# Paired heads in the row-maximum scores of eight batches, a reordered load queue, scales computed on ScalarE and merged last exponent scores

### What is the reference?

```python
def _L0_xattn_ref(q, k, v, Wc, bc):              # q = layernorm(x), k = v = ctx_512
    qh = q.reshape(b, s, 4, 4, 16).transpose(0, 2, 3, 1, 4)
    kh = k.reshape(b, s, 4, 16).transpose(0, 2, 1, 3)
    vh = v.reshape(b, s, 4, 16).transpose(0, 2, 1, 3)
    scores = jnp.einsum('bghsd,bgtd->bghst', qh, kh) / 4
    probs = jax.nn.softmax(scores, axis=-1)
    out = jnp.einsum('bghst,bgtd->bghsd', probs, vh)
    return out.transpose(0, 3, 1, 2, 4).reshape(b, s, 256) @ Wc.T + bc

def _L0_ffn_ref(x, W1, b1, W2, b2, s_act1, s_act2):
    x_q = fake_quant(x, s1, -8, 7)               # s1 = s_act1, s2 = s_act2
    sw1 = max(abs(W1)) / 7                       # W1_q, W2_q: 4-bit, b1_q, b2_q: 32-bit
    h = jnp.einsum('bsd,fd->bsf', x_q, W1_q) + b1_q
    h_q = fake_quant(relu(h), s2, 0, 15)
    return jnp.einsum('bsf,df->bsd', h_q, W2_q) + b2_q

x = x + _L0_xattn_ref(_layernorm(x), ctx_512, ctx_512, Wc, bc)
x = x + _L0_ffn_ref(_layernorm(x), W1, b1, W2, b2, s_act1, s_act2)
```

### What does the change do?

For batches 8 to 15, Q is laid out with two heads of 16 in each block of 32 columns. Two transposes take the place of four, and ScalarE's copy fills only the even slots of QT. A second key tensor KP, 1 MB, loaded in two parts, holds the keys once in rows 0 to 15 (for the first head) and once in rows 16 to 31 (for the second), so that one matmul with 256 columns gives the maximum scores of two heads. The exponent scores still need each head in rows 0 to 15, so four DMAs per batch on SyncE's queue move the odd heads to the odd slots.

In the front, the broadcast of the projection bias BC and X of batches 8 to 11 are queued before the maxima of batch 0, and V of batches 0 to 3 after them. The transposes of Q of batches 1 and 2 go ahead of the second half of the scores of the batch before.

Three small multiplications for the scales of the sums leave VectorE and become four ScalarE activations after the first scaled piece of W1. The VectorE quantisations of periods 9 and 11 go ahead of the first row maximum. For batches 14 and 15, the exponent scores of all four groups are issued at once, in place of two halves with FFN or attention work between.

```diff
--- before.py
+++ after.py
@@ -3,7 +3,7 @@
 from contextlib import ExitStack
-def xattn_ffn(nc, x, kt, v1, wct, bc, w1t, b1, w2t, b2, s_act1, s_act2, out):
+def xattn_ffn(nc, x, kt, kp, v1, wct, bc, w1t, b1, w2t, b2, s_act1, s_act2, out):
     f32, bf16 = mybir.dt.float32, mybir.dt.bfloat16
     ALU, ACT, AX = mybir.AluOpType, mybir.ActivationFunctionType, mybir.AxisListType
@@ -20,6 +20,7 @@
     FIRST = [0, 4, 8, 12, 14, NB]
     NG = len(FIRST) - 1
     RING = 4
+    PAIRED = 8
     EPS = 1e-5
     MAGIC = 1.5 * 2.0 ** 23
@@ -39,7 +40,13 @@
         X = sb("X", [S, NB, D], f32)
         KT = sb("KT", [128, NB, S], f32)
+        KP = sb("KP", [128, NB - PAIRED, 2, S], f32)
         V1 = sb("V1", [S, NB, G, 32], f32)
         Q = sb("Q", [S, RING, HG, G, 32], f32)
@@ -128,6 +135,8 @@
         def chunk(chunks, b):
             return next(c for c, (i, j) in enumerate(chunks) if i <= b < j)
+        shifted = [sem(f"shifted{i}") for i in range(RING)]
+        kp_in = [sem("kp_in0"), sem("kp_in1")]
         x_in = [sem(f"x_in{c}") for c in range(len(CX))]
         kt_in = [sem(f"kt_in{c}") for c in range(len(CK))]
         v_in = [sem(f"v_in{c}") for c in range(len(CV))]
@@ -150,6 +159,7 @@
         h_done, relu_done, hm_done = sem("h_done"), sem("relu_done"), sem("hm_done")
         o_done, res_done = sem("o_done"), sem("res_done")
         amax_done, amt_done, mx_done, mxb_done, amb_done = (sem(n) for n in ("amax_done", "amt_done", "mx_done", "mxb_done", "amb_done"))
+        sw_done, ss_done, ch_done = sem("sw_done"), sem("ss_done"), sem("ch_done")
         scales, wm_done, wq_done, warm_done = sem("scales"), sem("wm_done"), sem("wq_done"), sem("warm_done")
         cs_done, tot_done, cor_done, bias_steps = sem("cs_done"), sem("tot_done"), sem("cor_done"), sem("bias_steps")
         one_zeroed, ones_ready, b2_zeroed, amx_zeroed = (sem(n) for n in ("one_zeroed", "ones_ready", "b2_zeroed", "amx_zeroed"))
@@ -216,6 +226,11 @@
         def heads(t, b):
+            if b >= PAIRED:
+                if t is Q:
+                    return Q[:, b % RING, 0:HG // 2, :, :]
+                return X[:, b, :].rearrange("p (g j e) -> p j g e", g=G, j=HG // 2)
             if t is Q:
                 return Q[:, b % RING, :, :, 0:HD]
             return X[:, b, :].rearrange("p (g h d) -> p h g d", g=G, h=HG)
@@ -247,11 +262,20 @@
                 a, b = CV[c]
                 sp.dma_start(V1[:, a:b, :, :], v1[:, a:b, :, :]).then_inc(v_in[c], 16)
+            def load_pairs(c, a, b):
+                sp.dma_start(KP[:, a - PAIRED:b - PAIRED, :, :], kp[:, a - PAIRED:b - PAIRED, :, :]).then_inc(kp_in[c], 16)
+            def shift(b):
+                r = b % RING
+                sp.wait_ge(qts_done, b + 1)
+                for g in range(G):
+                    sp.dma_start(QT[32 * g:32 * g + HD, r, 1::2, :], QT[32 * g + HD:32 * g + 32, r, 0::2, :]).then_inc(shifted[r], 16)
             def loads(p):
                 if p == 0:
-                    sp.dma_start(BC[:, :], bc.rearrange("(a n) -> a n", a=1).to_broadcast([S, D])).then_inc(bc_in, 16)
-                    load_x(4)
+                    load_v(0)
                 if p == 1:
                     load_k(2)
                     load_x(5)
@@ -261,21 +285,29 @@
                     load_v(1)
                 if p == 3:
                     load_k(3)
+                if p == 4:
+                    load_pairs(0, PAIRED, 12)
                 if p == 5:
                     load_v(2)
+                if p == 6:
+                    load_pairs(1, 12, NB)
             load_x(0)
             load_k(0)
             load_x(1)
             load_x(2)
             load_k(1)
             load_x(3)
-            load_v(0)
+            sp.dma_start(BC[:, :], bc.rearrange("(a n) -> a n", a=1).to_broadcast([S, D])).then_inc(bc_in, 16)
+            load_x(4)
             def maxima(b):
                 r = b % RING
                 sp.wait_ge(nmt_done, b + 1)
+                if b >= PAIRED:
+                    sp.wait_ge(shifted[r], 16 * G * ((b - PAIRED) // RING + 1))
                 for q in range(3 if b == 0 else 4):
                     sp.dma_start(QT[HD::32, r, :, 32 * q:32 * q + 32], NMT[32 * q:32 * q + G * HG, b % 2, :]).then_inc(nm_row[r], 16)
@@ -287,6 +319,8 @@
             for p in range(NB):
                 maxima(p)
                 loads(p)
+                if PAIRED <= p + 1 < NB:
+                    shift(p + 1)
                 for k in UNITS[p]:
                     store(k)
             for k in range(4, NB):
@@ -336,7 +370,7 @@
                 for k in steps:
                     if k == 0:
                         pool.wait_ge(bias_in, 32)
-                        pool.wait_ge(scales, 8)
+                        pool.wait_ge(scales, 5)
                         pool.tensor_tensor(B1, B1, SC[:, RSS:RSS + 1].to_broadcast(list(B1.shape)), ALU.mult).then_inc(bias_steps, 1)
                     if k == 1:
                         pool.tensor_tensor(B2, B2, SC[:, RSS + 1:RSS + 2].to_broadcast(list(B2.shape)), ALU.mult).then_inc(bias_steps, 1)
@@ -353,6 +387,7 @@
                     if k == 7:
                         pool.tensor_scalar(B, B, 2.0 ** 31, -2.0 ** 31, ALU.min, ALU.max).then_inc(bias_steps, 1)
                     if k == 8:
+                        pool.wait_ge(ch_done, 1)
                         pool.tensor_tensor(B1, B1, SC[:, CH:CH + 1].to_broadcast(list(B1.shape)), ALU.mult).then_inc(bias_steps, 1)
                     pool.wait_ge(bias_steps, k + 1)
@@ -477,10 +512,8 @@
                 small(vec.reciprocal(SC[:, RMX:RMX + 2], AMAX[:, :]), 3)
                 vec.tensor_scalar(SC[:, RMX:RMX + 2], SC[:, RMX:RMX + 2], QMAX, 1.0, ALU.mult, ALU.mult).then_inc(scales, 1)
-            def scales_of_sums():
-                small(vec.tensor_scalar(SC[:, SW:SW + 2], AMAX[:, :], 1.0 / QMAX, 1.0, ALU.mult, ALU.mult), 5)
-                small(vec.tensor_tensor(SC[:, SS:SS + 2], SA[:, :], SC[:, SW:SW + 2], ALU.mult), 6)
-                vec.tensor_tensor(SC[:, CH:CH + 1], SC[:, SS:SS + 1], SC[:, RSA + 1:RSA + 2], ALU.mult).then_inc(scales, 1)
+            def one_over_scales():
+                dve.wait_ge(ss_done, 2)
                 vec.reciprocal(SC[:, RSS:RSS + 2], SC[:, SS:SS + 2]).then_inc(scales, 1)
             def total():
@@ -557,9 +590,9 @@
             FIRST_PAIR = {9: 0, 11: 6}
             LAST_PAIR = {9: 2, 10: 4, 13: 8, 14: 10, 15: 12}
             for p in range(NB):
-                row_max(p, 0)
                 if p in FIRST_PAIR:
                     quantise(FIRST_PAIR[p])
+                row_max(p, 0)
                 if p == 2:
                     for w, c in SEARCH[p][:3]:
                         abs_max(w, c)
@@ -585,7 +618,7 @@
                     vec.tensor_tensor(SC[:, S1SQ:S1SQ + 1], SA[:, 0:1], SA[:, 0:1], ALU.mult).then_inc(square_ready, 1)
                     vec.reciprocal(SC[:, RSA:RSA + 2], SA[:, :]).then_inc(scales, 1)
                 if p == 5:
-                    scales_of_sums()
+                    one_over_scales()
                 if p == 9:
                     total()
@@ -634,7 +667,10 @@
             def q_out(b):
                 act.wait_ge(qt_done, b + 1)
                 wait(act, sexp_done, 2 * (b - RING) + 2)
-                sc.copy(QT[:, b % RING, :, :], P_QT[:, :].rearrange("p (h s) -> p h s", h=HG)).then_inc(qts_done, 1)
+                if b < PAIRED:
+                    sc.copy(QT[:, b % RING, :, :], P_QT[:, :].rearrange("p (h s) -> p h s", h=HG)).then_inc(qts_done, 1)
+                else:
+                    sc.copy(QT[:, b % RING, 0::2, :], P_QT[:, 0:2 * S].rearrange("p (j s) -> p j s", j=HG // 2)).then_inc(qts_done, 1)
             def sums1(a, b):
                 for c, (first, _) in enumerate(CX):
@@ -673,6 +709,15 @@
                 t = W1R[:, :, c * FW:(c + 1) * FW] if w == 0 else W2R[:, c * SW_:(c + 1) * SW_, :]
                 sc.activation(t, t, ACT.Identity, bias=MAG[:, 0:1],
                               scale=SC[:, RMX + w:RMX + w + 1]).then_inc(wm_done, 1)
+            def scales_of_sums():
+                sc.activation(SC[:, SW:SW + 2], AMAX[:, :], ACT.Copy, scale=1.0 / QMAX).then_inc(sw_done, 1)
+                act.wait_ge(sw_done, 1)
+                for w in range(2):
+                    sc.activation(SC[:, SS + w:SS + w + 1], SC[:, SW + w:SW + w + 1], ACT.Copy, scale=SA[:, w:w + 1]).then_inc(ss_done, 1)
+                act.wait_ge(ss_done, 2)
+                sc.activation(SC[:, CH:CH + 1], SC[:, SS:SS + 1], ACT.Copy, scale=SC[:, RSA + 1:RSA + 2]).then_inc(ch_done, 1)
             def load_w1(c):
                 act.dma_start(W1R[:, :, 2 * c * FW:2 * (c + 1) * FW], w1t[:, :, 2 * c * FW:2 * (c + 1) * FW]).then_inc(w_in[0][c], 16)
@@ -713,8 +758,9 @@
                     first_maxima()
                 if p == 1:
                     act.dma_start(WCT[:, :, :], wct).then_inc(wct_in, 16)
-                if p in (1, 2):
-                    load_w2(p - 1)
```

(52 more changed lines are left out.)

### Where does the old version spend its time?

One profiled execution on the slowest core, in us unless ns is written; L12 is line 12 of the kernel. 1 busy time (PEld: TensorE's weight loads), 2 busy tenths in 40 slices (PEclk: granted clock), 3 DMA queues, 4 the chain that ended last, 5 costly groups with the idle time before them and its releaser, 6 DMA issues.

```text
span 142.4 us, 3484 instructions
## 1 busy us (share of the span) xinstructions
PE 126.5 (89%) x1188; PEld 79.7 (56%) x1188; DVE 115.2 (81%) x232; ACT 89.8 (63%) x152; POOL 84.8 (60%) x189
## 2 busy tenths in 40 slices
PE   7999929878876899998998999999999999999691
PEld 2476525546535475645574775748453535777470
DVE  4488968999899998799799997999999467864253
ACT  4136637929583979877595476556677575667660
POOL 3571199999998688888878572343528161680000
PEclk9999999999999999999999999999999999999999
DMA  3993886140005000000000010100100101111213
GB/s 107 299 275 115 263 328 207 9 143 14 1 1 153 2 1 7 1 1 1 6 1 2 3 43 2 44 25 14 33 13 5 37 0 41 35 50 62 74 44 111
DMA packets 7928, 9.15 MB, mean 64 GB/s; under 512 B 3171, under 2 KB 5862, under 8 KB 7910
## 3 DMA queue, kind: packets, MB, share of 16 engines
q1 hardware_dynamic: 5868, 6.56, 14.4%
q10 hardware_dynamic: 2042, 2.37, 5.7%
HBM read 6.69 MB, written 2.10 MB: 62 GB/s over the span
## 4 chain that ended last, share of the span: by engine, by line
PE 54%; DVE 19%; issue 8%; ACT 6%; POOL 5%; DMA 3%; SPq 1%; POOLq 0%; DVEq 0%; ACTq 0%
PE P_S L766 9%; PE P_PJ L833 7%; PE P_S L771 7%; DVE NMAX L496 7%; PE P_AT L820 6%; PE P_H L867 5%; PE P_AT L877 5%; DMA QT<-NMT 3%; PE P_PJ L919 3%; PE P_QT L761 3%; PE P_S L877 3%; DVE AS L519 2%; PE P_QT L867 2%; DVE HM L538 2%; DVE ON L523 2%
## 5 line engine op out<-in xcount | busy, mean ns | idle before, releaser
L632 ACT ACTIVATE PR<-P_S 128x1024 f32<-128x1024 f32 x32 | 32.7, 1022 | 17.7 <-PE P_S L771 17.5
L496 DVE TENSOR_REDUCE NMAX<-P_S 128x8 f32<-128x1024 f32 x32 | 38.5, 1209 | 5.5 <-PE P_S L766 5.3
L771 PE MATMUL P_S<-QT,KT 32*128 32x512 f32 x128 | 36.1, 637 | 6.7 <-DVE NMAX L496 4.0
L766 PE MATMUL P_S<-KT,QT 32*128 32x128 f32 x512 | 36.0, 282 | 0.5 <-ACT QT L637 0.5
L766 PEld LDWEIGHTS P_S<-KT,QT 32*128 32x128 f32 x512 | 30.5, 186 | 2.2 <-ACT QT L637 2.0
L667 ACT ACTIVATE HF<-P_H,B,SC 128x512 f32<-128x512 f32 (+1 forms) x24 | 16.9, 706 | 11.4 <-PE P_H L867 11.1
L771 PEld LDWEIGHTS P_S<-QT,KT 32*128 32x128 f32 x128 | 9.9, 183 | 20.3 <-issue 16.9
L378 POOL TENSOR_SCALAR VE<-MV,SC 128x1 f32<-128x1 f32 x16 | 6.2, 384 | 22.6 <-DVE MV L514 21.8
L833 PE MATMUL P_PJ<-WCT,ONT 128*128 128x256 f32 x64 | 17.2, 392 | 1.5 <-DVE ONT L529 1.5
L538 DVE TENSOR_SCALAR HM<-HF 128x1024 f32<-128x1024 f32 (+2 forms) x22 | 12.4, 568 | 7.2 <-ACT HF L667 3.9
L820 PE MATMUL P_AT<-PR,V 128*32 128x512 f32 x128 | 17.0, 604 | 0.1
(11 more groups left out here) (114 smaller groups left out, 202.6 us busy)
## 6 DMA issues: line engine op xcount, KB each, us to landing
out_x<-X SPq DMA_DIRECT2D x16, 128.0 KB, 1.8
X<-in_x SPq DMA_DIRECT2D x3, 512.0 KB, 5.3
W1R<-in_w1t ACTq DMA_DIRECT2D x2, 512.0 KB, 5.8
W2R<-in_w2t ACTq DMA_DIRECT2D x2, 512.0 KB, 5.5
QT<-NMT SPq DMA_DIRECT2D x63, 2.0 KB
V<-in_v SPq DMA_DIRECT2D x2, 256.0 KB, 4.7
KT<-in_kt SPq DMA_DIRECT2D x1, 512.0 KB, 3.7
V<-in_v SPq DMA_DIRECT2D x1, 512.0 KB, 3.8
```

The source lines that it names most:

```text
L496: vec.tensor_reduce(NMAX[:, b % 2, 2 * HG * j:2 * HG * (j + 1)].rearrange("p (g h) -> p g h", h=HG), P_S[:, 2 * j:2 * j + 2, :].rearrange( ...
L632: sc.activation(PR[:, b % 2, 2 * j:2 * j + 2, :], P_S[:, 2 * j:2 * j + 2, :], ACT.Exp).then_inc(pr_done, 1)
L766: return mm(P_S[:, g, hh * S:(hh + 1) * S], QT[rows, b % RING, hh, :], KT[rows, b, :], start=True, stop=True, tile_position=(32 * g, 0))
L771: return mm(P_S[:, g, :], KT[rows, b, :], QT[rows, b % RING, :, :].rearrange("p h s -> p (h s)"), start=True, stop=True, tile_position=(32 ...
```

### How fast was the old version?

| quantity | value |
|---|---|
| median of 3 runs | 144.87 us (144.73 to 146.46) |
| the profiled execution's own time | 144.25 us |
| its span in the profile | 142.4 us |
| PE busy | 126.5 us (89%), 1188 instructions |
| weight loads (PEld) busy | 79.7 us (56%) |
| DVE busy | 115.2 us (81%) |
| ACT busy | 89.8 us (63%) |
| POOL busy | 84.8 us (60%) |
| chain that ended last | PE 54%, DVE 19%, issue 8%, ACT 6%, POOL 5%, DMA 3% |
| L766, maximum scores, x512 | 36.0 us busy, mean 282 ns |
| L771, exponent scores, x128 | 36.1 us busy, mean 637 ns |
| L761, transposes of Q, x64 | 10.3 us busy, mean 283 ns |
| DMA QT<-NMT, x63 on SyncE's queue | 2.0 KB each |

### What happened to the run time?

The kernel now needs 3.2% less time.

The changed kernel takes 140.72 us (median of 4 runs, 140.15 to 141.02), the kernel before 144.97 us beside it (144.73 to 146.46). The ratio is 0.968, with a 95% interval of 0.961 to 0.975. The profiled execution took 140.15 us, its span is 138.4 us, against 142.4 us before.

The account below looks back on a forecast made before the run. TensorE was taken to bound the kernel from period 8, VectorE close behind. Gains of 1.7 + 1.6 + 0.6 + 0.3 = 4.2 us turn 144.87 into 140.7 us, range 138.0 to 143.6.

Parts of the forecast that it names:

- Pairing keeps the columns: Scores from period 8 on: half the maximum matmuls but equal columns, freeing about 0.05 us a half, 0.1 us a period.
- two transposes less: Transposes of Q from period 8 on: two fewer save half of 0.44 us, 0.22 us a period.
- Over eight periods the prediction counted 1.7 us: Periods from 8 on: 0.3 us a period, 2.4 us over eight batches, 1.7 counted because some periods start waiting for VectorE.
- That VectorE, busy for 6.24 of 6.60 us, would cap the gain: Periods from 8 on: at most about 0.36 us a period can be won before VectorE takes over from TensorE.
- Exponent scores of four groups in the time of two: Last two batches: four groups in different row groups take about 1.1 us in place of two times 1.06 us.
- 1.6 us for the two last batches: Last two batches: 1.0 us gained for each; with TensorE on the chain, 1.6 of the 2.0 us counted.
- 0.6 us for the scale multiplications taken off VectorE in period 5: Period 5, VectorE on the chain: small scale operations leaving it save 0.54 us and waits around, some 0.6 us.
- 0.3 us in the front: Front: the wait for batch 1's rows (4.75 us of DMA) stays; earlier BC and transposes give perhaps 0.3 us.
- The strongest way to the slower side: SyncE's queue, nine issues a period for five: late maxima lose half a microsecond in eight periods; about 146.5 us.

### Why the total came out right and several of its terms did not

The prediction said 140.7 us and 140.72 us was measured. The 4.25 us between the medians have no single cause; the two largest parts are 1.4 us of TensorE's clock and 1.2 us of the pairing of heads.

The pairing: added alone to the kernel before it made the ratio 0.992 (0.988 to 0.996), and the stretch from the first ReLU of period 8 to the last row maximum took 43.9 to 44.6 us in nine traces with paired heads and 45.4 and 45.5 us in two without. Taken out of the changed kernel alone it brought the longer stretch back (45.43 us), but not a longer total (140.71 us). So the gain of the stretch is shown, and in the total only on top of the kernel before.

The exponent scores of the last two batches at once give 0.7 to 0.8 us: with them undone the stretch behind the last row maximum went from 37.2 back to 37.9 us, and the total from 140.93 to 141.41 us, within the spread.

What is left at full clock, 2.65 - 1.2 - 0.7 = about 0.7 us, lies by difference in the front half, shared by the loads, the transposes and the edits of period 5, none of which is measurable in the total by itself. The two traces put 1.9 us there; the one of before is of a run 0.7 us above its median at full clock, and the difference is not explained.

A further 1.4 us (144.97 - 143.58) goes to TensorE's granted clock, which fell in 14 of 27 runs of the kernel before (median 145.2 us, against 143.58 us at full clock) and in none of eight runs of the changed one. The clocks of the four runs behind the 144.97 us are not recorded; all four lie above the slowest run at full clock (144.29 us). The last 0.2 us is the median of four runs (140.72) against that of eight (140.93).

Step by step:

- Pairing keeps the columns and so frees only 0.05 us for each half of the scores; two transposes less save 0.22 us. Right: a half went from 1.10 to 1.07 us, the transposes from 0.44 to 0.22 us, a period from 6.64 to 6.31 us. With the pairing taken out of the changed kernel the period was 6.64 us again. Over eight periods the prediction counted 1.7 us; measured are 1.2 us, because only the three periods behind the second row maximum of period 12 have the full 0.33 us each (18.95 against 19.93 us together). Ahead of them the chain passes again and again through VectorE's row maxima: from the second row maximum of period 8 to that of period 11 it takes 21.01 us after and 21.53 us before, and the 0.5 us are lost again in the next period (6.31 against 5.78 us). With the pairing alone that period kept its 5.79 us; the new order of VectorE's quantisations is not what loses it, as two kernels that have it, with the three scale multiplications on VectorE again, took 5.89 and 5.90 us there. The six with them on ScalarE and the heads paired took 6.30 to 6.32 us. Why the scales move that period is open.
- That VectorE, busy for 6.24 of 6.60 us, would cap the gain: right as a mechanism; it is busy for 6.10 of 6.31 us now, and in periods 8 to 11 the chain goes through it.
- Exponent scores of four groups in the time of two, since they lie in different row groups: right, 1.07 us for eight instructions against 1.06 us for four. The Trainium skill says, in "TensorEngine Tiling (Array Packing)", section Key Properties, that tiles operate independently and can run matmuls in parallel; this trace agrees.
- 1.6 us for the two last batches: mis-sized, 0.7 us. The prediction priced a removed piece of TensorE's work by its length and did not ask what TensorE did next. In batch 14 the second half had filled a wait for ScalarE's activation of YT (1.12 us); with it gone TensorE waits 1.2 us there. Only behind batch 15 did it give something, until VectorE's division became the chain.
- 0.6 us for the scale multiplications taken off VectorE in period 5, where VectorE was on the chain: wrong in two ways that do not cancel. On the spot the edits gained 1.6 us by the first row maximum of period 6, more than counted, as the two small VectorE multiplications had lasted 0.53 and 0.55 us and TensorE's order had cost 0.6 us besides. At the end, each undone alone cost nothing: 140.34 us with the multiplications on VectorE again, 140.20 us with the transpose of the weight maximum ahead of the attention again, both below the 140.93 us of the changed kernel. Both together cost 0.1 us by the medians and 0.6 us by the trace. The step that failed is that VectorE would stay on the chain: in the changed kernel the chain lies on GpSimd from 27.5 to 56.9 us, up to the bias that the first ReLU waits for, and GpSimd's share of the chain rose from 5% to 20%. With the multiplications on VectorE again it is 2%. A saving ahead of a stretch that has another limit is not carried through it.
- 0.3 us in the front for the earlier load of the bias BC and the earlier transposes, with TensorE's wait for the maxima of batch 1 to stay: the wait itself went from 2.5 to 0.5 us, so that step was wrong. But it had hidden other work: the first row maximum of period 3 starts at 21.65 us against 21.75 us before; behind BC and X the maxima of batch 0 were read at 14.97 us, against 13.39 us before, and TensorE's work moved into the time of the later wait. Loads back in their old order cost 0.6 us at the first ReLU and nothing in the total (140.86 us).
- The strongest way to the slower side, SyncE's queue with nine issues a period bringing the maxima late (146.5 us): it did not happen. TensorE waited for the maxima's DMAs only once, for 0.5 us in the front, and the periods got shorter.
- The clock was not in the sum at all. The early transposes of Q were counted as a small gain; at full clock they seem to cost 0.9 us (140.93 against 140.0 us with them put back, two runs). In a trace with them in the old place and all else changed, TensorE was busy for only 1.14 us of the 2 us before 16 us, and then the granted clock stood at about 0.5, the 1.2 GHz level, until 23 us; two of four such runs had the lower clock and took 142.7 and 142.9 us. Over all kernels with the old place the mean clock was below 0.99 in 24 of 41 runs, over all with the early place in 1 of 33. That early transposes make the fall rare is the reading that fits both counts; it is argued and not shown, as 37 of the 41 runs come from kernels that also have the loads of the front in the old order. In the two traces with a fall TensorE had just waited 0.86 and 1.00 us for the maxima of batch 0; in the six with early transposes, the new order of loads and no fall that wait was 0.62 us or less, or did not occur. Which of the engine's pauses in the front decides was not isolated, and the one fall with early transposes shows that they are no guarantee.

So the total was right partly by luck: terms too large (pairing 1.7 for 1.2, last batches 1.6 for 0.7, together 1.4 us) were made up by 1.4 us of clock that the sum did not have.

What stays open: with the pairing taken out the total did not move (140.71 us). In its trace the front was 0.6 us shorter, and TensorE read the maxima of batch 0 no later than 6.6 us after the first row maximum, without a wait. In six other traces with the same code up to there, two of them of the changed kernel itself, it read them 7.1 to 7.8 us after it. So these maxima arrive at times that vary by 0.7 us without any edit, and the kernel without pairing lies 0.5 us ahead of that range; whether that is chance no run tells.

### What carries over to other kernels?

Price a removed piece of work by what the engine waits for next, and not by its own length: a half of the scores of 1.06 us in front of a 1.12 us wait for another engine was worth nothing. Follow a local gain up to the next stretch with another limit before adding it to the sum: three small multiplications taken off VectorE gave 0.9 us on the spot, 0.5 us once GpSimd had become the limit, and 0.15 us at the last row maximum. And look at the spread of the runs and the granted clock of each before taking the median as the baseline: a third of this gain (1.4 of 4.25 us) goes with the clock of the kernel before.

### What did the runs show of the hardware?

- The granted clock can halve after a stretch in which TensorE is partly idle, and not only after a long full stop. In the changed kernel with the transposes of Q of batches 1 and 2 in their old place TensorE was busy 1.14 us of the 2 us up to 16 us (it had waited 0.86 us for a DMA); the clock then read 0.53 and 0.50 for almost 7 us although TensorE was busy in all of that time, and was back at 1.00 from 23 us on. In the profiled execution of before TensorE stood idle from 17.9 to 20.4 us, waiting for DMA, and the clock stayed at 1.00 (the window is below). The Trainium skill, in "TensorE: Matmul & The Clock Gate", section What's actually happening, says that the gate is set by how busy the array has been recently; that fits the first case, and the second shows that one idle stretch of that length does not always bring it down.

```profile
18.00:20.00 2.00, 0.00 (x0) 0.00 (x0) 1.97 (x5) 0.33 (x2) 2.00 (x3) 1.00 1.03 378
```

- A VectorE operation on two elements in each partition can take as long as GpSimd's beside it. The timeline of the kernel before, VectorE's and GpSimd's lines:

```profile
41.26 0.16 DVE L481 TENSOR_SCALAR SC<-AMAX 128x2 f32<-128x2 f32 x1
...
41.36 1.78 POOL L387 TENSOR_SCALAR W1T<-W1R 128x512 bf16<-128x512 f32 x3
...
41.46 0.53 DVE L482 TENSOR_TENSOR SC<-SA,SC 128x2 f32<-128x2 f32 x1
...
42.02 0.55 DVE L483 TENSOR_TENSOR SC<-SC 128x1 f32<-128x1 f32 x1
...
42.49 0.15 DVE L484 RECIPROCAL SC<-SC 128x2 f32<-128x2 f32 x1
```

The two multiplications of two tensors take 0.53 and 0.55 us, about one of GpSimd's three (1.78 us together, 0.6 us each), while the one-tensor operations around them take 0.15 us. In the changed kernel with the multiplications on VectorE and the transpose of the weight maximum in its old place, the first took 0.53 us and ended with the last of GpSimd's three (44.33 us), and the second took 0.16 us, although GpSimd had by then begun to normalise Q (44.31 us, 0.57 us). So not every GpSimd operation holds it up. That they wait for GpSimd's conversion is argued from these times; no run took it away. The Trainium skill, in "GPSIMD Engine Reference", section Specifications, says that GpSimd's SBUF interfaces are shared with VectorE, with contention where a VectorE instruction has two SBUF inputs. The 0.53 and 0.55 us of the two-input operations beside the 0.15 us of the one-input ones agree with that; the 0.16 us of a two-input operation, measured beside a GpSimd operation on SBUF, does not.
